# Every fourth group's first unit: row maxima from row-tiled products, row sums by ones on TensorE

**Trace summary.** How to read it: one execution, slowest core, us unless ns; L and a number is a source line. 1 busy time by engine, 2 the same in 40 slices (tenths; PEclk the granted TensorE clock), 3 DMA queues, 4 the chain that set the end, 5 groups by cost and what they waited for, 6 DMA issues and landing times.

```text
span 1670.6 us, 34222 instructions
## 1 busy us (share of the span) xinstructions
PE 1602.0 (96%) x11931; PEld 685.3 (41%) x11931; DVE 1184.2 (71%) x1790; ACT 1195.6 (72%) x3057; POOL 1239.8 (74%) x1223
## 2 busy tenths in 40 slices
PE   9988999989999899998999999999999989999988
PEld 4333344434444344443444434443344434444433
DVE  7787776787667766686767866678676776667762
ACT  3476787777777777687776787866787777777762
POOL 0277767887788779887688776798768897678865
PEclk9999999999999999999999999999999999999999
DMA  7323312333224422243122532233312322222121
GB/s 214 118 36 74 89 41 64 96 85 76 52 65 98 91 56 52 79 112 79 46 58 71 126 70 49 61 86 101 86 41 63 99 77 63 52 58 71 44 66 51
DMA packets 182951, 125.97 MB, mean 75 GB/s; under 512 B 104734, under 2 KB 157214, under 8 KB 182332
## 3 DMA queue, kind: packets, MB, share of 16 engines
q1 hardware_dynamic: 182300, 123.40, 29.6%
q10 hardware_dynamic: 480, 0.39, 0.1%
HBM read 41.40 MB, written 17.02 MB: 35 GB/s over the span
## 4 chain that ended last, share of the span: by engine, by line
PE 77%; ACT 6%; issue 6%; POOL 4%; DVE 3%; SPq 3%; DMA 1%; POOLq 0%; ACTq 0%; DVEq 0%
PE pJ L576 30%; PE pO L820 13%; PE pJ L801 10%; PE pS L774 3%; PE pJ L797 3%; PE pJ L671 3%; PE pJ L675 3%; PE pJ L672 3%; POOL acc L1311 2%; SPq L1415 2%; PE pS L756 2%; PE pJ L740 2%; ACT pS L940 2%; ACT PT L920 2%; PE pS L757 1%
## 5 line engine op out<-in xcount | busy, mean ns | idle before, releaser
L1311 POOL TENSOR_TENSOR acc<-acc,PT 128x512 f32<-128x512 f32 (+1 forms) x714 | 874.7, 1262 | 15.8 <-PE pO L820 10.8
L920 ACT ACTIVATE PT<-pJ 128x512 f32<-128x512 f32 (+1 forms) x1080 | 614.7, 583 | 328.8 <-PE pJ L801 313.2
L801 PE MATMUL pJ<-QK 97*128 97x512 f16 (+3 forms) x1280 | 384.5, 318 | 5.5 <-ACT acc L920 3.4
L1172 DVE TENSOR_REDUCE mx<-pS 128x3 f32<-128x1536 f32 (+3 forms) x264 | 377.4, 1440 | 0.0
L1156 DVE TENSOR_REDUCE mx<-pS 128x1 f32<-128x384 f32 (+3 forms) x330 | 209.0, 636 | 139.9 <-PE pS L757 138.0
L1168 DVE TENSOR_REDUCE mx<-pJ 128x1 f32<-128x512 f32 (+3 forms) x264 | 151.7, 585 | 180.0 <-PE pJ L774 117.5
L820 PE MATMUL pO<-PT,V 128*32 128x512 f32 (+2 forms) x2800 | 259.4, 484 | 1.1 <-ACT PT L920 1.1
L940 ACT ACTIVATE pS<-pS,a 128x128 f32<-128x128 f32 (+1 forms) x480 | 251.3, 527 | 1.2
L797 PE MATMUL pJ<-QK 128*128 128x128 f16 x1024 | 180.6, 221 | 13.3 <-ACT PT L920 10.0
L576 PE MATMUL pJ<-xT,wh_k 128*128 128x512 f16 x512 | 192.5, 378 | 0.0
L576 PE MATMUL pJ<-wh_v,xT 128*128 128x512 f16 x512 | 189.9, 379 | 1.4 <-ACT acc L920 1.3
(11 more groups left out here) (177 smaller groups left out, 2681.8 us busy)
## 6 DMA issues: line engine op xcount, KB each, us to landing
QK<-sg SPq DMA_DIRECT2D x762, 64.0 KB, 2.0
xs<-in_x SPq DMA_DIRECT2D x60, 256.0 KB, 3.2
xr<-in_x SPq DMA_DIRECT2D x58, 256.0 KB, 3.1
out<-xr SPq DMA_DIRECT2D x58, 256.0 KB, 2.5
QK<-aT SPq DMA_DIRECT2D x256, 1.0 KB, 1.7
QK<-in_x SPq DMA_DIRECT2D x8, 256.0 KB, 4.0
rq<-moved SPq DMA_DIRECT2D x120, 2.0 KB, 1.8
QK<-in_mqk SPq DMA_DIRECT2D x2, 512.0 KB, 10.0
```

The source lines that it names most:

```text
L801: ins = e.matmul(slot[:, to:to + 512 - q0], k4[0:97, j, kc], q4[0:97, j, q0:512], start=True, stop=True)
L920: e.activation(probabilities_at(i), bank("t", i)[:, 0:cols], ACT.Exp, scale=SS).then_inc(s_p, 1)
L1172: e.tensor_reduce(mx[:, par, part, :].rearrange("p (j q) -> p j q", q=4)[:, 0:3, qi], pS[:, :, c0:c0 + w], AX.X, ALU.max).then_inc(s_m0, 1)
L1311: e.tensor_tensor(a, a, PT[:, RING_AT[i] % NPT, 0:width * len(heads)].rearrange("p (j q) -> p j q", j=len(heads)), ALU.add).then_inc(s_ap, 1)
```

**Starting point.**

| | us |
|---|---|
| median of 3 runs (lowest, highest) | 1674.78 (1673.03, 1677.13) |
| profiled execution, its span | 1672.39, 1670.6 |
| TensorE busy | 1602.0 (96%) |
| ScalarE busy | 1195.6 (72%) |
| VectorE busy | 1184.2 (71%) |
| GpSimd busy | 1239.8 (74%) |
| share of TensorE in the chain that ended last | 77% |
| TensorE's listed waits from 742 to 793 us (a fourth group's row unit) | 4.6 |
| the same from 640 to 742 us (two groups before it) | 0.3 |

**Computes.**

```
xn = layernorm(x)
q, k, v = (xn @ W.T + b), split into 16 heads of 32
scores = q @ k.T / sqrt(32)
scores = where(i % 256 >= j % 256, scores, -1e30)
attn = softmax(scores) @ v
x + (attn @ Wo.T + bo) * silu(clip((xn @ sign(Wf).T) * scale + bias))
```

**Change tried.** The first units of every fourth group (8 of 32 even units, `LATE`) are no longer row units. Their maxima come from three batches of row-tiled products, as for odd units; their sums are products of ones with the probability tiles, placed just ahead of each product with V (`DIRECT`), with no additions on GpSimd and no trip through DRAM. All their tiles are in the ring. The four products with V of an even unit make one run in place of two (`RUNS`). Batches whose time is within 0.4 slots of a run are put right ahead of it (`beside_run`). The times of the table are all new, among them the one of the low halves of x on VectorE ("hl", from -0.01 to 0.56).

```diff
 EARLY = (0, 2)
-ADDED = [n for n in range(NU) if n % NQS or n in EARLY]
+LATE = tuple(n for n in range(0, NU, 2) if n // 2 % NG == 3)
+ADDED = [n for n in range(NU) if n % NQS or n in EARLY or n in LATE]
...
+SNAP = 0.4
+RUNS = ((0, 1, 2, 3),), ((0, 1), (2, 3), (4, 5), (6, 7))
...
+def at_pv(n, kb):
+
+    k, run = run_of(n, kb)
+    return at_t(T_LAST[n, run[-1]]) + TM["pv"][n % NQS][k] + 0.005 * (kb - run[0])
...
+def beside_run(t):
+
+    near = min(RUN_AT, key=lambda r: abs(r - t))
+    return near - 0.03 if abs(near - t) < SNAP else t
...
-RING = [i for i, (n, kb, w, hs) in enumerate(T_TILES) if kb > 0 or n not in ADDED]
+RING = [i for i, (n, kb, w, hs) in enumerate(T_TILES) if kb > 0 or n not in ADDED or n in LATE]
...
-DIRECT = {2: (0, 1, 2, 3), NU - 3: (4, 5, 6, 7), NU - 1: (4, 5, 6, 7)}
+DIRECT = {n: (0, 1, 2, 3) for n in LATE}
+DIRECT.update({2: (0, 1, 2, 3), NU - 3: (4, 5, 6, 7), NU - 1: (4, 5, 6, 7)})
...
-def at_pv(n, kb):
-
-    return at_t(T_LAST[n, kb | 1]) + TM["pv"][n % NQS * 2 + kb // 2] + 0.01 * (kb & 1)
+def at_direct(n, kb):
+
+    run = run_of(n, kb)[1]
+    return at_pv(n, run[0]) - 0.02 + 0.005 * (kb - run[0])
```

More of the change, by code:

```diff
@@ L39 @@
 TM = {
[L40 to L43, removed]
[12 rows of a table removed]
[L56 to L71, removed]
+    "s": ((22.56, 26.23, 20.02, 18.35, 28.09, 33.07, 35.87), (23.57, 19.62, 27.69, 18.36, 29.7, 31.95, 34.59), (22.68, 20.27, 25.52, 18.23, 31.96, 33.71, 35.33), (25.8, 19.28, 18.35, 22.63, 36.1, 36.28, 29.77)),
+    "s0": (18.19, 15.81, 24.31, 21.12, 30.89, 34.44, 37.58),
+    "e": ((-9.23, -6.52, 1.08), (11.75, 9.77, 12.47)),
+    "l": (4.36, 2.3, 8.5),
+    "held": (1.17, -0.33, 1.13, 1.57, 1.44, 1.76, 1.04, -0.12),
[12 rows of a table added]
+    "gate": (-0.35, -1.57, 5.93, 4.32, 6.4),
+    "ln": ((-48.41, -43.19, -29.04, 38.58), (-76.07, 4.95, -0.16, 26.81), (-16.01, -0.24, -22.05, 8.08)),
+    "mx": (0.63, 0.16, -0.14),
+    "sh": (2.29, 1.85),
+    "c": ((1.28, 1.07), (0.57, 1.27), (-0.97, 1.39), (1.47, -3.45)),
+    "ex": (0.18, 1.13),
+    "mv": (2.21,),
+    "stage": (-0.68, 0.2),
+    "hl": (-6.41, 0.56),
+    "pr": (-0.1,),
+    "add": (2.93,),
+    "nrm": (-0.12, -0.29, 2.36, 4.03),
+    "out": (4.92, 5.12, 2.04),
+    "hi": ((7.88, 7.64), (8.36, 4.87)),
+    "vst": (0.4,),
+    "res": (0.06, 0.91),
 }
 EARLY = (0, 2)
-ADDED = [n for n in range(NU) if n % NQS or n in EARLY]
+LATE = tuple(n for n in range(0, NU, 2) if n // 2 % NG == 3)
+ADDED = [n for n in range(NU) if n % NQS or n in EARLY or n in LATE]
 ROW = [n for n in range(NU) if n not in ADDED]
@@ L81, with at_t, run_of @@
 T_TILES, T_FIRST, T_LAST = [], {}, {}
+for _n in range(NU):
+    for _kb in range(4 * (_n % NQS) + 4):
+        _w = 512 - max(0, P * (_kb - 4 * (_n % NQS)))
+        _heads = max(h for h in (1, 2, 4) if h * _w <= 512)
+        T_FIRST[_n, _kb] = len(T_TILES)
+        T_TILES += [(_n, _kb, _w, range(j, j + _heads)) for j in range(0, 4, _heads)]
+        T_LAST[_n, _kb] = len(T_TILES) - 1
+def at_t(i):
+    return i + 0.3
+SNAP = 0.4
+RUNS = ((0, 1, 2, 3),), ((0, 1), (2, 3), (4, 5), (6, 7))
+def run_of(n, kb):
+    return next((k, run) for k, run in enumerate(RUNS[n % NQS]) if kb in run)
+def at_pv(n, kb):
+    k, run = run_of(n, kb)
+    return at_t(T_LAST[n, run[-1]]) + TM["pv"][n % NQS][k] + 0.005 * (kb - run[0])
+RUN_AT = [at_pv(n, run[0]) for n in range(NU) for run in RUNS[n % NQS]]
+def beside_run(t):
+    near = min(RUN_AT, key=lambda r: abs(r - t))
+    return near - 0.03 if abs(near - t) < SNAP else t
 for _n in range(NU):
@@ L94 @@
             for _blocks in (((0, 128, 0), (1, 256, 128)), ((2, 384, 0),), ((3, 512, 0),)) if _part == _n % NQS else tuple(((q, 512, 0),) for q in range(4)):
-                BATCHES.append((38 * (_n // 2 - 1) + (TM["e"][_n // 2] if _n % NQS == 0 else TM["s"][_n // 2 % NG] if _n > 1 else TM["s0"])[_k], (_n, _part, _blocks)))
+                BATCHES.append((beside_run(38 * (_n // 2 - 1) + (TM["e"][_n // 2] if _n in EARLY else TM["l"] if _n in LATE else TM["s"][_n // 2 % NG] if _n > 1 else TM["s0"])[_k]), (_n, _part, _blocks)))
                 _k += 1
[L97 to L102, removed]
 CHUNKS.sort(key=lambda c: c[0])
@@ L175, in at_last @@
     return at_s(last_batch(n)) if n in ADD_AT else at_c(C_LAST[n])
-def at_t(i):
-    return i + 0.3
-def at_pv(n, kb):
-    return at_t(T_LAST[n, kb | 1]) + TM["pv"][n % NQS * 2 + kb // 2] + 0.01 * (kb & 1)
+def at_direct(n, kb):
+    run = run_of(n, kb)[1]
+    return at_pv(n, run[0]) - 0.02 + 0.005 * (kb - run[0])
 def at_bank(n):
-    return at_pv(n, DIRECT[n][0] & ~1) - 0.02 if n in DIRECT else at_sums(n)
+    return at_direct(n, DIRECT[n][0]) if n in DIRECT else at_sums(n)
 def at_sums(n):
     if n == NU - 1:
-        return max(at_pv(n, 7) + TM["sm"][2], at_pv(n, 7) - 0.02 + 0.004)
+        return max(at_pv(n, 7) + TM["sm"][2], at_direct(n, 7) + 0.004)
     if n == NU - 3:
-        return max(at_pv(n, 7) + TM["sm"][3], at_pv(n, 7) - 0.02 + 0.004)
+        return max(at_pv(n, 7) + TM["sm"][3], at_direct(n, 7) + 0.004)
     if not ADDS_P[n]:
-        return at_pv(n, DIRECT[n][-1])
-    return at_pv(n, 3) + TM["sm"][0] if n % NQS == 0 else at_pv(n + 1, 1) + TM["sm"][1]
+        return at_direct(n, DIRECT[n][-1])
+    return at_pv(n, 3) + TM["sm"][0] if n % NQS == 0 else at_pv(n + 1, 0) + TM["sm"][1]
 FIRST = -84.67
@@ L419, in build @@
         s_bp, s_br = sm("s_bp"), sm("s_br")
-        s_xt, s_qk, s_vp, s_fp, s_op, s_sm = sm("s_xt"), sm("s_qk"), sm("s_vp"), sm("s_fp"), sm("s_op"), sm("s_sm")
+        s_xt, s_qk, s_vp, s_fp, s_op = sm("s_xt"), sm("s_qk"), sm("s_vp"), sm("s_fp"), sm("s_op")
+        s_sm = [sm(f"s_sm{i}") for i in range(2)]
         s_hi, s_lo, s_xd = sm("s_hi"), sm("s_lo"), [sm(f"s_xd{i}") for i in range(2)]
@@ L513, in last_half, with sums_made @@
             return to[:, (GN - 1) % NSLOT, 512 + 256 * h:768 + 256 * h]
+        def sums_made(n):
+            return s_sm[n % NQS], sum(m % NQS == n % NQS for m in ADDED[:ADD_AT[n] + 1])
         def outputs_taken(n):
@@ L521, in probabilities_at @@
             n, kb, width, heads = T_TILES[i]
-            if kb == 0 and n in ADDED:
+            if i not in RING_AT:
                 return sums_of(n)[:, heads[0], :]
@@ L714, in direct_sums @@
             def direct_sums():
-                for n in DIRECT:
+                for n in sorted(DIRECT):
                     for kb in DIRECT[n]:
-                        yield at_pv(n, kb & ~1) - 0.02 + 0.01 * (kb & 1)
+                        yield at_direct(n, kb)
                         first, last = T_FIRST[n, kb], T_LAST[n, kb]
@@ L728, in direct_sums @@
                         if not ADDS_P[n] and kb == DIRECT[n][-1]:
-                            ins.then_inc(s_sm, 1)
+                            ins.then_inc(s_sm[n % NQS], 1)
             def row_sums():
@@ L872, in stage_qk @@
                             ln.wait_ge(*placed(gn - 1, half))
-                            if o == 0 and 2 * gn - 2 in EARLY:
+                            if o == 0 and 2 * gn - 2 in ADDED:
                                 ln.wait_ge(s_S, last_batch(2 * gn - 2) + 1)
@@ L899, in store_v @@
                             if b == 1:
-                                ln.wait_ge(s_sm, ADD_AT[EARLY[-1]] + 1)
+                                ln.wait_ge(*sums_made(EARLY[-1]))
                             ins = e.activation(V[:, s:s + n, t, :], bank("v", b, t)[:, g * P:(g + n) * P].rearrange(
@@ L912, in probabilities @@
                         if n > 1:
-                            ln.wait_ge(s_sm, ADD_AT[n - 2] + 1)
+                            ln.wait_ge(*sums_made(n - 2))
                     elif RING_AT[i] >= NPT:
@@ L955, in shifts @@
                         ln.wait_ge(s_aT, m - 1)
+                        if m - 2 in C_LAST:
+                            ln.wait_ge(s_e, C_LAST[m - 2] + 1)
                         e.activation(a16[:, 0, 0:16], mx[:, 0, 0, :], ACT.Copy, scale=-SS).then_inc(s_a16, 1)
@@ L1164, in maxima @@
                     par = m % 2
-                    if m > 1:
+                    if m - 2 in C_LAST:
+                        ln.wait_ge(s_ac, C_LAST[m - 2] + 1)
+                    elif m > 1:
                         ln.wait_ge(s_a16, ADD_AT[m - 2] + 1)
@@ L1200, in normalise @@
                         yield past("sm", n) + TM["nrm"][0]
-                        ln.wait_ge(s_sm, ADD_AT[n] + 1)
+                        ln.wait_ge(*sums_made(n))
                         ln.wait_ge(s_on, n)
@@ L1212, in outputs @@
                 for n in range(0, NU, 2):
-                    yield at_pv(n, 3) + TM["out"][0] if n not in EARLY else past("sm", n) + TM["nrm"][1] + 1.4
+                    yield at_pv(n, 3) + TM["out"][0] if n in ROW else past("sm", n) + TM["nrm"][1] + 1.4
                     ln.wait_ge(s_pv, units(n + 1))
```

**Effect.** The kernel now needs 1.5% less time.

The changed kernel takes 1648.86 us (median of 4 runs, 1646.58 to 1650.91), the kernel before beside it 1673.9 us: a ratio of 0.985, 95% interval 0.9826 to 0.9875, or 25 us less.

What follows compares the result with a forecast made beforehand. The prediction took TensorE, busy for 96% of the span, to bound the kernel. Its terms, -20 + 12 - 6 - 2 = -16 us with 2 us given back for new waits, gave 1660.8 us; it predicted 1661 us, from 1648 to 1672 us.

Steps and rivals of the forecast that it cites:

- TensorE's waits sit in the fourth groups and go with the row units, -20 us: TensorE in fourth groups: nearly all of 22.4 us of row-unit waits sit there; 20 us go with those units.
- the three listed kinds: The three kinds of TensorE wait that a row unit brings: 10.0 + 6.3 + 6.1 = 22.4 us.
- A late unit adds 1.5 us to TensorE, +12 us in all: TensorE work per late unit: scores save 2.1 us, three batches cost 1.4 us, sums 2.2 us; eight units add 12 us.
- One run in place of two, -6 us: TensorE's products with V in 32 even units: one way in and out saved each, 0.2 us, 6 us in all.
- batches beside runs, -2 us: TensorE's batches set beside runs: about 0.1 us saved each, 2 us if some twenty are new.
- New waits, +2 us: TensorE's new order: 2 us given back, as a later single run waits for all probabilities of its unit.
- The way to the slower side, that waits turn up again at other lines: ScalarE's and VectorE's whole-group backlog keeps the waits; only +12 and -8 us count: 1679 us; slower by over 0.3%: 0.13.
- its sum of -14 us: Whole kernel: terms of -20 + 12 - 6 - 2 = -16 us, with 2 us given back for new waits, giving 1660.8 us.

**Why the time came out where it did, and which reasons held.**

The main cause. Each fourth group of heads began with a row unit, a unit whose row sums ScalarE makes by taking the exponentials of full score rows once more; the other sums come from additions on GpSimd and a product of ones on TensorE that adds up their result. In the kernel before, the interval between two outputs that holds such a row unit was, in six of eight groups, held by two limits that ended within about 0.3 us of each other: GpSimd's last addition before the product of ones (VectorE's statistics of x, GpSimd's factors, and eleven additions queued behind them), and ScalarE's exponentials of the row unit, behind which TensorE waited for banks and probabilities. The change eases both: the row unit is gone, and the product of ones stands about four slots (score tiles) later in TensorE's order, right ahead of the products with V, with six additions behind the factors. The interval fell from 52.7 to 48.2 us in seven of eight groups, 31 us in all; the other intervals grew by 7.5 us, which leaves 23 us, against 25 us measured. It is still GpSimd's last addition that releases the product, 0.05 us before it. TensorE's unfilled time in this interval hardly fell (6.2 to 5.6 us, estimated from starts); 4.0 us of its columns went to other intervals. Those have fewer changes of tiling and less waiting (1.4 and 2.2 us less for each four groups), and so grew by little.

Three measurements show that these limits held the kernel before and that the place of the product counts. With the row unit's exponentials made narrow alone, the kernel before took 1678.8 us and not less; with four of the additions behind the factors made narrow as well, 1646.2 us. And with the product of ones moved back 3.8 slots in eight groups, the changed kernel took 1708.4 us and not 1648.9 us, its wait for GpSimd grown from 1.0 to 6.3 us; some 24 us of these 60 us lie in a lower granted clock. The Trainium skill, "PSUM — Partial Sum Buffer", section "Engine vs sequencer instructions", says that the queues of ScalarE, VectorE and GpSimd are strictly first in, first out. The traces agree: with four additions ahead of the factors made narrow, GpSimd stood 3.89 us before the factors and ended no sooner.

For the terms of the forecast an estimate from the starts of TensorE's instructions helps. A full product of 512 columns starts 0.216 us after the one before it; a way in and out of a narrow tiling adds 0.21 us for a batch of row-tiled products, 0.23 us for products of 32 columns, and 0.33 us for both side by side. Counted so, between the two profiled executions columns rose by 6 us, ways fell by 10 us, and the rest (waits and slow stretches) fell by 20 us, from 123 to 103 us. Point by point:

- *TensorE's waits sit in the fourth groups and go with the row units, -20 us, because ScalarE is overloaded there.* The place was right: 21.3 of the 22.4 us of the three listed kinds stood there, and 3.8 us are left. The reason was half of it: with ScalarE alone relieved nothing was gained. The listed wait for GpSimd, 0.31 us, looked harmless because TensorE came there just as late; it was the other limit.
- *A late unit adds 1.5 us to TensorE, +12 us in all.* This nearly held. In columns a late unit costs -2.1 us for the row unit's scores, +0.75 us for 1,792 columns of batches and +2.2 us for the sums at 0.88 us for 512: 0.8 us, 6 to 7 us for eight. With the three ways of its batches into the row tiling, the changed kernel, by the estimate above, has 10 us more of columns and ways than the same kernel with row units again.
- *One run in place of two, -6 us, and batches beside runs, -2 us.* This is the term that was mis-sized most. Four ways for each four groups went with the single runs, as taken, about 7 us in all. Four more went because the sums of the odd units now stand directly ahead of a run, another 7 us that the forecast had not seen. Of the batches 10 touch a run after and 9 before, for each four groups, so that term is next to nothing. With the late batches' own ways counted, four groups have 41 ways after and 47 before. But putting the two runs back in the changed kernel cost 53 us and not 8 us, as TensorE then waited for ScalarE to take the output (11.6 us) and for a bank from VectorE (20.2 us): the belief that a run is worth only its switches did not hold.
- *New waits, +2 us.* They were larger: listed waits of batches for VectorE's maxima rose by 7.7 us, those of the product of ones for GpSimd by 5.0 us. Other waits went that the forecast had left out, as those for a row of zeros that a DMA brings (7.9 to 2.2 us).
- *The way to the slower side, that waits turn up again at other lines.* It happened in part: in the fourth groups the listed waits are 32.6 us before and 29.6 us after. Where the late units alone stood in the old table, the kernel took 1705.4 us.

So the forecast of 1661 us was 12 us high. The range held the time. By the estimate above its sum of -14 us was some 6 us short in the ways saved, 2 us in the late units (12 us where 10 us came) and 2 us in the waits. That the waits came so near is in part luck: those that were to go did go, but others took most of their place in the fourth groups, and the forecast did not see what set the length of that interval, the time at which one product could start and how much work stood behind it.

What stays open: the four additions behind the factors were not narrowed without ScalarE's exponentials, so that ScalarE would hold the interval by itself in the kernel before is inferred from the changed kernel with row units again (1687.6 us, interval 52.4 us, the product 1.5 us after the last addition). What moving the low halves of x on VectorE did by itself was not tried, nor was setting batches beside runs. How the gain divides among the parts of the change is not shown either, as each part taken back alone cost more than the whole gain. The chain that starts with VectorE's statistics was shortened from GpSimd's side only.

**What to carry to other kernels.**

Before costing a change by the listed waits, find a beat that recurs (an output for each group) and see which engine's last instruction ends the long ones; a product that starts 0.05 us after its input each time stands at a limit, however small its listed wait. Where two limits end together, relieving one shows nothing or even a loss, so test them in pairs. Then count the work in such an interval: what can move out of it may cost little, where another engine sets its end (here 4.7 us of columns made the other three intervals 1.2 us longer). Where engines run fixed in-order queues, shortening what is queued behind a slow input can be worth more than removing work ahead of it. Moving a waiting product later behind other work helps only where the rest of the order has room: in the old table with late units the same move took the kernel from 1705.4 to 1748.8 us.

**What the runs showed of the hardware.**

A wait of a few microseconds could cost TensorE more than its length. In the kernel before, with the row unit's exponentials narrowed, TensorE waited 2.98 us for GpSimd, and its next products ran at half clock; the product of ones took 1.93 us there and 1.06 us elsewhere. The windows of that kernel (stretch, its length, busy time of PE, PEld, DVE, ACT, POOL with counts, clock, DMA share, GB/s):

```profile
775.00:782.00 7.00, 6.63 (x35) 2.03 (x35) 4.38 (x7) 2.98 (x9) 1.45 (x2) 0.54 0.65 152
782.00:787.00 5.00, 5.00 (x47) 2.46 (x42) 2.92 (x6) 2.87 (x10) 0.14 (x1) 1.00 0.38 90
```

35 products in 7 us at a mean clock of 0.54, against 57 in the same stretch of the kernel before; TensorE counts as busy in both. It was not so each time: with four additions ahead of the factors narrowed as well, the product after one wait of 3.50 us ran at full clock. With the product of ones moved back, whose waits are 6.3 us, the mean clock of the whole run was 0.979, against 0.993 for the changed kernel: 1.4% of 1705 us, some 24 us of full speed, lies in the clock. The Trainium skill, "TensorE: Matmul & The Clock Gate", section "What's actually happening", says that the throttled state is the default and that activity releases it, with levels of 1.2 and 2.4 GHz. The traces agree as far as they go: with the product moved back, the granted clock was 0.50, the lower of the two levels, during that product in six groups, each time after a wait of 6.3 us, and 1.00 in the other three intervals between.
